# Preparing weight tiles ahead of two stage changes, and the identity matrix from DRAM, in a fused attention and ternary-FFN kernel on one core

## Chip, cores and metric

One NeuronCore of one Trainium2 chip. The metric is the device time of one execution in microseconds (us). The kernel before has a median of 1038.55 us over 3 runs.

## What is computed

```python
xn = layernorm(x)                                   # x: 4 batches x 512 tokens x 1024
q, k, v = split(xn @ Wqkv + bqkv)                   # 256 wide each
attn = softmax(q @ k.T / sqrt(256)) @ v @ Wo + bo
gate, up = (xn/128) @ w_gate.T, (xn/128) @ w_up.T   # 2752 wide; ternary weights with one scale
q8 = trunc(clip(silu(gate) * up * 128, -128, 127))
down = trunc(clip((q8 @ w_down.T) * 128, -128, 127))
out = x + attn + down                               # float32
```

## The kernel before

Everything is computed from float16 pairs: a float32 operand is split into a high part (the value divided by a unit and rounded to float16) and a low part (what is left). A product is then two or three float16 matmuls. Splitting one tile of weights is a chain over three engines: VectorE (DVE) takes the largest absolute value (`block_max`, L598; for the down weights `dn_max`, L908), GpSimd (POOL) takes the maximum over the partitions (`reduce_max`, L303), DVE makes the scales (`block_scales`, L610 to L621), ScalarE (ACT) writes the high part (`high`, L1006), DVE subtracts it (`part_error`, L627), ACT writes the low part (`low`, L1011) and adds up its absolute values (L1014), and POOL reduces these sums over the partitions to a flag `has_lo` (`low_parts`, L307). TensorE (PE) reads that flag into registers ahead of each weight tile and branches (`by_low_parts`): where every low part is zero, as it is with ternary weights, it jumps past a body of matmuls that includes the low parts to one that leaves them out. The last matmul of a tile waits until the next tile's parts and flag are made (`parts_made(following)`, `down_parts_made`).

Stages, in the order of PE:

- **Start.** POOL builds a 128x128 identity, PE runs 64 transposes of it as a warm-up (L447), then transposes the normalised batch 0 (L336) and makes its queries, keys (L347 on) and values.
- **Attention**, four batches in a loop of three; `batch(b)` on DVE and ACT handles batch b's softmax and batch b+1's projections. `copy_v` (L721) takes V out of PSUM; `attn_high`, `attn_low` (L1049, L749) split the attention output.
- **Gate/up.** A half tile, called tile 0 (`half_block`, 64 rows each of gate and up), whose four jobs (one for each 512 tokens) run amid the end of attention of batch 3, then 21 whole tiles of 128 rows each, two buffers (`par` 0 and 1, the tile number modulo 2). Tile 1 uses buffer 1, tile 21 (`NI`) buffer 1. A job is 16 matmuls (half tile) or 32 (whole tile), then silu on ACT, product and quantisation on DVE (`job_b`).
- **Down.** 8 tiles of 128 output features with 22 matmuls for each 512 tokens, plus 6 of the projection by Wo (L545). For tile 0 of these, the projections of all four batches come first.

Each engine runs its own instruction stream in the order in which the code below is written; semaphores order them. All loads are issued by SyncE (SP) in program order, so a load that waits holds back the ones written behind it. The buffers that matter here: `gu_in` holds the float32 gate/up tile that is being split; `dn_in` and `wo_in` lie over `xn` of batch 0, which PE reads until the first job of tile 21 is done. The weights of down tile 0 come in two pieces: 16/22 into `gu_in`, the rest into `dn_in`. POOL's stream is `reduce_max` and `low_parts` by turns (`for n in range(IT + HT)`), so the maximum of a tile follows the flag of the tile before.

## Time and profile before

| what | value |
|---|---|
| median of 3 runs | 1038.55 us (1036.76 to 1038.78) |
| the profiled execution | 1037.41 us, its span 1035.4 us |
| PE busy | 998.8 us, 96% of the span |
| DVE, ACT, POOL busy | 631.0, 508.5, 23.7 us |
| mean granted clock of PE | 0.992 of 2.4 GHz |

The span runs from the first to the last instruction in the trace; the 2.0 us between it and the execution's time lie around it. A busy PE has no more to give than its clock, so the time to look for is where PE stands idle or where its clock is granted at half.

### The profile page before, as it was taken

Reading aid. Unit: us, or ns where it says so; the run is one execution under the profiler, and the core shown is the slowest. Engines: PE = TensorE matmul, PEld = TensorE weight load, DVE = VectorE, ACT = ScalarE, POOL = GpSimd, SP = SyncE. Lnnn points to the kernel's source line nnn. Section 1 sums busy time; section 2 is a strip of 40 time slices with the busy share of each in tenths; the row PEclk is TensorE's granted clock in tenths of the full one; section 3 lists DMA queues with packets and bytes.
Section 4 is the critical chain, followed back from the end, with each engine's and each line's share of the span. In section 5 each row is a group of like instructions: output and inputs, shape, how many; then the busy total and the mean of one; then the engine's idle time right before and its main releaser. Section 6 shows DMA issues by size and latency. Waiting matters only on the chain.

```text
span 1035.4 us, 13514 instructions
## 1 busy us (share of the span) xinstructions
PE 998.8 (96%) x4864; PEld 478.2 (46%) x4864; DVE 631.0 (61%) x1193; ACT 508.5 (49%) x722; POOL 23.7 (2%) x71
## 2 busy tenths in 40 slices
PE   4999999998999999999999999999999979999997
PEld 4466565643444444444444444444444434444443
DVE  4865645365565555555555555565555587888865
ACT  2563436375444454455445554444445555555541
POOL 0000000000000000000000000000000000000000
PEclk9999999999999999999999999999999989999999
DMA  5220200000111111111111110011111244444421
GB/s 228 82 82 1 82 0 4 38 20 23 43 42 41 41 41 41 41 41 41 41 41 41 41 30 17 34 41 41 41 42 62 78 158 143 143 142 142 142 92 41
DMA packets 14586, 64.19 MB, mean 62 GB/s; under 512 B 1872, under 2 KB 3024, under 8 KB 9424
## 3 DMA queue, kind: packets, MB, share of 16 engines
q1 hardware_dynamic: 14544, 63.58, 17.2%
q8 instruction: 32, 0.52, 0.2%
q14 instruction: 10, 0.08, 0.0%
HBM read 55.19 MB, written 8.39 MB: 61 GB/s over the span
## 4 chain that ended last, share of the span: by engine, by line
PE 94%; issue 2%; ACT 2%; DVE 1%; POOL 0%; POOLq 0%
PE ps L489 28%; PE ps L494 28%; PE ps L570 15%; PE ps L545 4%; PE ps L366 2%; PE ps L368 2%; PE ps L370 2%; PE ps L393 2%; PE ps L414 2%; PE ps L379 1%; PE ps L383 1%; PE ps L381 1%; PE ps L336 1%; PE ps L447 1%; PE ps L347 1%
## 5 line engine op out<-in xcount | busy, mean ns | idle before, releaser
L489 PE MATMUL ps<-xn,gu_hi 128*128 128x512 f16 x1376 | 522.6, 380 | 5.7 <-issue 5.6
L494 PE MATMUL ps<-xn,gu_hi 128*128 128x512 f16 x1376 | 522.5, 380 | 0.0
L489 PEld LDWEIGHTS ps<-xn,gu_hi 128*128 128x128 f16 x1376 | 134.8, 98 | 170.0 <-issue 8.2
L494 PEld LDWEIGHTS ps<-xn,gu_hi 128*128 128x128 f16 x1376 | 134.8, 98 | 162.4 <-issue 1.2
L570 PE MATMUL ps<-act_q,xn 128*128 128x512 f16 x704 | 162.2, 382 | 7.1 <-issue 7.1
L860 DVE SCALAR_TENSOR_TENSOR sig<-ps,descale,sig 128x512 f32<-128x512 f32 x84 | 63.0, 750 | 150.3 <-ACT sig L1164 150.3
L1164 ACT ACTIVATE sig<-ps,descale 128x512 f32<-128x512 f32 x84 | 56.8, 677 | 155.0 <-PE ps L494 155.0
L570 PEld LDWEIGHTS ps<-act_q,xn 128*128 128x128 f16 x704 | 68.8, 98 | 101.5 <-issue 24.5
L1129 ACT ACTIVATE mag<-sig 128x512 f32<-128x512 f32 (+1 forms) x88 | 55.4, 629 | 90.0 <-DVE sig L860 87.6
L843 DVE TENSOR_SCALAR rnd<-mag 128x512 f32<-128x512 f32 (+1 forms) x120 | 51.0, 425 | 72.1 <-ACT mag L1129 71.8
L850 DVE SCALAR_TENSOR_TENSOR sgn<-tmp,sgn 128x512 f16<-128x512 f32 (+1 forms) x120 | 83.1, 692 | 4.1
L1006 ACT ACTIVATE gu_hi<-gu_in,to_unit 128x1024 f16<-128x1024 f32 (+1 forms) x44 | 47.3, 1122 | 48.4 <-DVE to_unit_n L621 48.4
L627 DVE SCALAR_TENSOR_TENSOR gu_in<-gu_hi,unit,gu_in 128x1024 f32<-128x1024 f16 (+1 forms) x44 | 53.5, 1257 | 25.1 <-ACT gu_hi L1006 25.1
L1129 ACT ACTIVATE mag<-ps,descale 128x512 f32<-128x512 f32 x32 | 21.9, 683 | 82.0 <-PE ps L545 81.6
L1132 ACT ACTIVATE sgn<-sig 128x512 f16<-128x512 f32 (+1 forms) x88 | 53.9, 613 | 0.0
L846 DVE TENSOR_SCALAR tmp<-rnd 128x512 f32<-128x512 f32 (+1 forms) x120 | 51.2, 427 | 4.1
L1011 ACT ACTIVATE gu_lo<-gu_in,to_unit_n 128x1024 f16<-128x1024 f32 (+1 forms) x44 | 49.4, 1122 | 7.4 <-DVE gu_in L627 7.4
L1014 ACT ACTIVATE gu_in<-gu_in,to_unit_n 128x1024 f32<-128x1024 f32 (+2 forms) x45 | 51.0, 1132 | 0.0
L598 DVE TENSOR_REDUCE wmax<-gu_in 128x2 f32<-128x2048 f32 (+1 forms) x22 | 49.1, 2234 | 2.4 <-issue 2.4
L545 PE MATMUL ps<-attn_t,xn 128*128 128x512 f16 x192 | 46.5, 381 | 0.0
L366 PE MATMUL ps<-xn,act_q 128*128 (+1 forms) x96 | 36.4, 379 | 0.4 <-DVE xn L696 0.4
L368 PE MATMUL ps<-xn,act_q 128*128 (+1 forms) x96 | 36.4, 379 | 0.0
(118 smaller groups left out, 925.3 us busy)
## 6 DMA issues: line engine op xcount, KB each, us to landing
gu_in<-w_gu SPq DMA_DIRECT2D x21, 1024.0 KB, 4.8
xn<-w_down SPq DMA_DIRECT2D x7, 1408.0 KB, 6.5
act_q<-x_tok SPq DMA_DIRECT2D x16, 512.0 KB, 6.0
xn<-x_feat SPq DMA_DIRECT2D x8, 1024.0 KB, 5.7
out<-gu_hi SPq DMA_DIRECT2D x16, 256.0 KB, 2.2
out<-gu_lo SPq DMA_DIRECT2D x16, 256.0 KB, 2.0
act_q<-w_qkv SPq DMA_DIRECT2D x3, 1024.0 KB, 11.5
gu_in<-w_down SPq DMA_DIRECT2D x1, 1024.0 KB, 4.8
```

The lines of the kernel that those rows point to most:

```text
L366: nc.tensor.matmul(ps[:, f, :], wqkv_hi[:, f, k, :], xpart(b, 0, k, 0, CH), start=(k == 0), stop=False)
L368: nc.tensor.matmul(ps[:, f, :], wqkv_hi[:, f, k, :], xpart(b, 1, k, 0, CH), start=False, stop=False)
L489: nc.tensor.matmul(dst, gu_hi[:, par, g, k, :], xn[:, c, 0, k, :], start=(k == 0), stop=False)
L494: mm = nc.tensor.matmul(dst, gu_hi[:, par, g, k, :], xn[:, c, 1, k, :], start=False, stop=(k == KT - 1))
L545: mm = nc.tensor.matmul(ps[:, 2 * c + 1, :], wo_parts[:, par, w_lo, d * P:(d + 1) * P], attn_t[:, a_lo, d, c * CH:(c + 1) * CH], start=(d ...
L570: mm = nc.tensor.matmul(dst, dn_hi[par][0:n, i, :], q, start=(i == 0 and not low), stop=(i == IT - 1))
L627: nc.vector.scalar_tensor_tensor(w, hi, scale, w, ALU.mult, ALU.subtract).then_inc(werr_ok, 1)
L850: nc.vector.scalar_tensor_tensor(sgn[0:n, buf, :], tmp[0:n], ONES_DOWN, sgn[0:n, buf, :], ALU.subtract, ALU.mult).then_inc(signed_ok, 1)
L860: nc.vector.scalar_tensor_tensor(sig[:, buf, :], ps[:, 2 * c + 1, :], descale[:, par, 1:2], sig[:, buf, :], ALU.mult, ALU.mult).then_inc(i ...
L1129: nc.scalar.activation(mag[0:n, buf, :], src, ACT.Abs, scale=scale).then_inc(mag_ok, 1)
L1132: nc.scalar.activation(sgn[0:n, buf, :], src, ACT.Sign, scale=scale).then_inc(sgn_ok, 1)
L1164: nc.scalar.activation(sig[:, buf, :], ps[:, 2 * c, :], ACT.Silu, scale=descale[:, par, 0:1]).then_inc(silu_ok, 1)
```

## The change

Four edits.

1. The identity comes from a new input array in DRAM by the first DMA of SP, ahead of the loads of x. POOL's two instructions for it go, and the constant `eps` is written by DVE.
2. Gate/up tile 1 is split earlier: DVE takes the maximum ahead of `copy_v(B - 1)`, makes the scales between its halves, and the errors behind it; ACT makes the high part behind `prob_t_high(B - 2)` and the low part ahead of `exps(B - 1)`.
3. The second piece of down tile 0's weights, and its Wo, go to the first buffer of `gu_hi` (`in_hi0`), which is free when the four jobs of gate/up tile 20 are done. So `dn_in` is free for down tile 1 at the end of tile 21's first job, and its load no longer waits for the low parts of down tile 0.
4. DVE takes the maximum of down tile 1 ahead of job 2 of tile 21, and its scales behind job 3; ACT makes the low parts of down tile 1 ahead of `job_c` 0 of down tile 0.

```diff
+        in_hi0 = gu_hi[:, 0, :, :, :].rearrange("p b k c -> p (b k c)").bitcast(F32)
         first_pieces = [(gu_in[:, :, :].rearrange("p a n -> p (a n)"), 0, FIRST),
-                        (dn_in[:, 0:DN - FIRST * P], FIRST, IT)]
+                        (in_hi0[:, 0:DN - FIRST * P], FIRST, IT)]
+        first_wo = in_hi0[:, DN - FIRST * P:DN - FIRST * P + DT * P]
...
+            sp.dma_start(ident[:, :], eye).then_inc(ident_ok, 16)
             load_x(0)
...
-            sp.wait_ge(gu_ready, NI * B + 1)
-            sp.dma_start(first_pieces[1][0], w_down[0][:, FIRST * P:DN]).then_inc(dn_in_ok, 16)
-            sp.dma_start(wo_in, w_o[0].rearrange("p d c -> p (d c)")).then_inc(wo_in_ok, 16)
+            sp.wait_ge(gu_ready, NI * B)
+            sp.dma_start(first_pieces[1][0], w_down[0][:, FIRST * P:DN]).then_inc(dn_second_ok, 16)
+            sp.dma_start(first_wo, w_o[0].rearrange("p d c -> p (d c)")).then_inc(wo_first_ok, 16)
             def load_down(h):
-                sp.wait_ge(lo_sum_ok, 2 * h + 2 * IT)
+                if isinstance(h, int) and h == 1:
+                    sp.wait_ge(gu_ready, NI * B + 1)
+                else:
+                    sp.wait_ge(lo_sum_ok, 2 * h + 2 * IT)
...
-            nc.gpsimd.memset(ident[:, :], 0.0).then_inc(ident0, 1)
-            nc.gpsimd.memset(eps[:, :], EPS).then_inc(eps_ok, 1)
-            pool.wait_ge(ident0, 1)
-            nc.gpsimd.affine_select(out=ident[:, :], in_=ident[:, :], compare_op=ALU.not_equal, fill=1.0,
-                                    base=0, pattern=[[-1, P]], channel_multiplier=1).then_inc(ident_ok, 1)
...
             batch(B - 2, more=False)
-            copy_v(B - 1)
+            gu_max(1, 1)
+            copy_v(B - 1, range(0, TT // 2))
+            gu_scales(1, 1)
+            copy_v(B - 1, range(TT // 2, TT))
+            gu_errors(1, 1)
             attn_low(B - 2)
             v_low(B - 1)
             row_maxima(B - 1, range(TT))
             exponent_biases(B - 1)
-            gu_max(1, 1)
             soft_normalise(B - 1)
-            gu_scales(1, 1)
...
             first_piece_max(0, dn_first_ok)
+            dn_max(0, 0, 16, first=True)
             job_b(NI, 1, 0)
-            dn_max(0, 0, 16, first=True)
             dn_scales(0, 0)
             job_b(NI, 1, 1)
-            dn_errors(0, 0, first_pieces)
+            dn_errors(0, 0, first_pieces, first_wo)
+            dn_max(1, 1, 16)
             job_b(NI, 1, 2)
             job_b(NI, 1, 3)
-            dn_max(1, 1, 32)
             dn_scales(1, 1)
...
                 prob_t_high(b)
+                if not more:
+                    gu_high(1, 1)
                 attn_high(b)
                 v_high(b + 1)
...
             batch(B - 2, more=False)
+            gu_low(1, 1)
             exps(B - 1)
...
             half_job(0)
             prob_t_high(B - 1)
-            gu_high(1, 1)
-            gu_low(1, 1, which=[0])
-            half_job(1, low_half=1)
+            half_job(1)
...
                 if not last:
                     dn_high(h + 1, 1 - par)
-                job_c(h, par, 0)
+                if not first:
+                    job_c(h, par, 0)
                 if not last:
                     wo_low(h + 1, 1 - par)
                     dn_low(h + 1, 1 - par)
-                for c in range(1, B):
+                for c in range(0 if first else 1, B):
                     job_c(h, par, c)
```

The head of POOL's stream, before; `ISA` at L299 and at the first L303 are configurations of the engine that stand ahead of an instruction of another kind, `gmax` and `has_lo` are outputs of the reductions over partitions.

```order
L296 MEMSET ident 128x128
L297 MEMSET eps 128x1
L299 ISA
L299 AFFINE_SELECT ident<-ident 128x128
L303 ISA
L303 ISA gmax<-wmax 128x2 x3
L312 ISA bias_max<-bias_col 128x2
L303 ISA gmax<-wmax 128x2
L307 ISA has_lo<-lo_sum 128x2
```
And after the change (line numbers are those of the changed file; L305 and L309 are the former L303 and L307):

```order
L301 UNCONDITIONAL_BRANCH
L305 ISA
L305 ISA gmax<-wmax 128x2 x3
L314 ISA bias_max<-bias_col 128x2
L305 ISA gmax<-wmax 128x2
L309 ISA has_lo<-lo_sum 128x2
```
The identity and one of the two configurations are gone, and POOL's first work is the reduction of the first maximum.

ACT at the end of attention, before, from `attn_high` of batch 2 (L1049) over the exponentials of batch 3 (L1036) and `half_job(0)` (L1139 to L1132) to the first low part of gate/up tile 1 (L1011):

```order
L1049 ACTIVATE attn_t<-ps 128x512 x2
L1031 ACTIVATE act_q<-act_q 128x1024
L1036 ACTIVATE act_q,row_sum<-ps,soft_bias,soft_scale 128x512 x4
L1139 ACT_TABLE_LOAD
L1139 ACTIVATE sig<-ps,descale 64x512
L1144 ACTIVATE mag<-ps,descale 64x512
L1129 ACTIVATE mag<-sig 64x512
L1132 ACTIVATE sgn<-sig 64x512
L1042 ACTIVATE act_q<-ps 128x4x128 x4
L1006 ACTIVATE gu_hi<-gu_in,to_unit 128x1024 x2
L1011 ACTIVATE gu_lo<-gu_in,to_unit_n 128x1024
```
And after, from `prob_t_high` of batch 2 (L1049) to `half_job(0)` (L1043 are the exponentials, L1013 the high part, L1018 and L1021 the low parts and their sums):

```order
L1049 ACTIVATE act_q<-ps 128x4x128 x4
L1013 ACTIVATE gu_hi<-gu_in,to_unit 128x1024 x2
L1056 ACTIVATE attn_t<-ps 128x512 x2
L1038 ACTIVATE act_q<-act_q 128x1024
L1018 ACTIVATE gu_lo<-gu_in,to_unit_n 128x1024
L1021 ACTIVATE gu_in,lo_sum<-gu_in,to_unit_n 128x1024
L1018 ACTIVATE gu_lo<-gu_in,to_unit_n 128x1024
L1021 ACTIVATE gu_in,lo_sum<-gu_in,to_unit_n 128x1024
L1043 ACTIVATE act_q,row_sum<-ps,soft_bias,soft_scale 128x512 x4
L1149 ACT_TABLE_LOAD
L1149 ACTIVATE sig<-ps,descale 64x512
```
The high part moved ahead of `attn_high` of batch 2, and both low parts ahead of the exponentials of batch 3.

DVE at the same place, before (L741 is `prob_t_low`, L598 the maximum of gate/up tile 1, L610 to L621 its scales):

```order
L741 TENSOR_TENSOR act_q<-ps,act_q 128x4x128 x4
L721 SCALAR_TENSOR_TENSOR act_q<-ps,rescale,act_q 128x256 x4
L749 SCALAR_TENSOR_TENSOR attn_t<-ps,attn_t 128x512 x2
L726 TENSOR_TENSOR act_q<-act_q 128x1024
L701 TENSOR_REDUCE neg_max<-ps 128x1 x4
L706 TENSOR_SCALAR soft_bias<-neg_max,soft_scale 128x4
L598 TENSOR_REDUCE wmax<-gu_in 128x2
L711 RECIPROCAL row_inv<-row_sum 128x4
L714 TENSOR_SCALAR act_q<-act_q,row_inv 128x512 x4
L610 TENSOR_SCALAR wtop<-gmax 128x2
```
And after (L600 is the maximum, L612 to L623 the scales, L629 the two errors, L723 `copy_v`, L751 `attn_low`):

```order
L743 TENSOR_TENSOR act_q<-ps,act_q 128x4x128 x4
L600 TENSOR_REDUCE wmax<-gu_in 128x2
L723 SCALAR_TENSOR_TENSOR act_q<-ps,rescale,act_q 128x256 x2
L612 TENSOR_SCALAR wtop<-gmax 128x2
L614 RECIPROCAL winv<-wtop 128x2
L615 TENSOR_SCALAR unit<-wtop 128x2
L616 TENSOR_SCALAR descale<-wtop 128x1
L618 TENSOR_SCALAR descale<-wtop 128x1
L622 TENSOR_SCALAR to_unit<-winv 128x2
L623 TENSOR_SCALAR to_unit_n<-winv 128x2
L723 SCALAR_TENSOR_TENSOR act_q<-ps,rescale,act_q 128x256 x2
L629 SCALAR_TENSOR_TENSOR gu_in<-gu_hi,unit,gu_in 128x1024 x2
```
The maximum stands ahead of all copies of V, the scales between their halves and the errors behind them.

ACT at the start of down tile 0, before, from the end of gate/up tile 21's job 3 (L1132 on `sig`): the high parts of down tile 1 (L1006), `job_c` 0 (L1129 and L1132 on `ps`), its low parts and their sums (L1011, L1014), and `job_c` 1.

```order
L1132 ACTIVATE sgn<-sig 128x512
L1006 ACTIVATE xn<-xn,to_unit 128x256
L1006 ACTIVATE xn<-xn,to_unit 128x1408 x2
L1129 ACTIVATE mag<-ps,descale 128x512
L1132 ACTIVATE sgn<-ps,descale 128x512
L1011 ACTIVATE xn<-xn,to_unit_n 128x256
L1011 ACTIVATE xn<-xn,to_unit_n 128x1408
L1014 ACTIVATE xn,lo_sum<-xn,to_unit_n 128x1408
L1011 ACTIVATE xn<-xn,to_unit_n 128x1408
L1014 ACTIVATE xn,lo_sum<-xn,to_unit_n 128x1408
L1129 ACTIVATE mag<-ps,descale 128x512
L1132 ACTIVATE sgn<-ps,descale 128x512
```
And after:

```order
L1142 ACTIVATE sgn<-sig 128x512
L1013 ACTIVATE xn<-xn,to_unit 128x256
L1013 ACTIVATE xn<-xn,to_unit 128x1408 x2
L1018 ACTIVATE xn<-xn,to_unit_n 128x256
L1018 ACTIVATE xn<-xn,to_unit_n 128x1408
L1021 ACTIVATE xn,lo_sum<-xn,to_unit_n 128x1408
L1018 ACTIVATE xn<-xn,to_unit_n 128x1408
L1021 ACTIVATE xn,lo_sum<-xn,to_unit_n 128x1408
L1139 ACTIVATE mag<-ps,descale 128x512
L1142 ACTIVATE sgn<-ps,descale 128x512
```
`job_c` 0 of down tile 0 moved behind the low parts of down tile 1.

## Rows read from the trace of the kernel before

**Rows 1.** Timeline of PE at four places: start, us, instruction [idle before it <- releaser]

```profile
11.96 8.91 PE L447 MATMUL ps<-ident 128*128 128x128 f32 x64 [11.96 <-POOL ident L299]
...
237.04 0.39 PE L489 MATMUL ps<-xn,gu_hi 128*128 128x512 f16 x1 [4.88 <-issue]
...
294.66 0.39 PE L489 MATMUL ps<-xn,gu_hi 128*128 128x512 f16 x1 [0.50 <-issue]
...
851.49 2.31 PE L570 MATMUL ps<-act_q,xn 128*128 128x512 f16 x5 [5.87 <-issue]
```

**Rows 2.** Busy time by stretch: stretch, length, each engine busy (instructions), granted PE clock, DMA share, GB/s

```profile
29.00:33.00 4.00, 3.90 (x11) 1.47 (x12) 4.00 (x3) 2.12 (x3) 0.00 (x0) 0.57 0.88 281
237.00:241.00 4.00, 3.96 (x11) 1.52 (x12) 3.20 (x7) 1.15 (x2) 0.00 (x0) 0.57 0.01 4
241.00:245.00 4.00, 4.00 (x21) 1.76 (x18) 1.46 (x1) 0.00 (x0) 0.36 (x1) 1.00 0.00 0
851.40:855.40 4.00, 3.91 (x10) 1.43 (x11) 3.80 (x13) 0.91 (x2) 0.36 (x1) 0.53 0.02 4
```

**Rows 3.** Timeline of POOL: flags of gate/up tiles 1, 3, down tiles 1, 2

```profile
230.16 0.36 POOL L307 PARTITION_ALL_REDUCE has_lo<-lo_sum  x1 [16.12 <-ACT gu_in L1014]
...
285.51 0.36 POOL L307 PARTITION_ALL_REDUCE has_lo<-lo_sum  x1 [12.08 <-ACT gu_in L1014]
...
843.08 0.36 POOL L307 PARTITION_ALL_REDUCE has_lo<-lo_sum  x1 [11.31 <-ACT xn L1014]
...
867.21 0.36 POOL L307 PARTITION_ALL_REDUCE has_lo<-lo_sum  x1 [13.81 <-ACT xn L1014]
```

**Rows 4.** DMA queue of instructions, 232.2 to 237 and 290 to 294.7: packets, MB, share

```profile
q8 instruction: 1, 0.02, 1.3%
...
q8 instruction: 1, 0.02, 1.4%
```

**Rows 5.** Timeline of the start, all engines

```profile
0.73 1.81 SPq L227 DMA_DIRECT2D act_q<-x_tok  x4
...
4.03 2.54 DVE L669 BATCH_NORM_STATS2 stats<-act_q 128x6 f32<-128x512 f32 x4 [4.03 <-DMA act_q<-x_tok]
...
11.62 0.28 POOL L299 TENSOR_SCALAR_AFFINE_SELECT ident<-ident 128x128 f32<-128x128 f32 x1 [10.65 <-issue]
...
13.72 2.28 DVE L598 TENSOR_REDUCE wmax<-act_q 128x2 f32<-128x2048 f32 x1
...
21.30 0.37 POOL L303 PARTITION_ALL_REDUCE gmax<-wmax  x1 [9.40 <-issue]
...
23.12 1.22 DVE L696 TENSOR_TENSOR xn<-ps,xn 128x1024 f16<-128x1024 f32 x1 [7.12 <-ACT xn L1003]
```

**Rows 6.** Timelines of DVE and ACT at the end of attention

```profile
194.36 0.88 DVE L721 SCALAR_TENSOR_TENSOR act_q<-ps,rescale,act_q 128x256 f32<-128x256 f32 x2 [2.42 <-PE ps L383]
199.60 0.88 DVE L721 SCALAR_TENSOR_TENSOR act_q<-ps,rescale,act_q 128x256 f32<-128x256 f32 x2 [4.37 <-PE ps L383]
...
202.19 0.60 ACT L1049 ACTIVATE attn_t<-ps 128x512 f16<-128x512 f32 x1 [11.42 <-PE ps L414]
...
211.43 0.78 ACT L1036 ACTIVATE act_q<-ps,soft_bias,soft_scale 128x512 f32<-128x512 f32 x1 [5.11 <-DVE soft_bias L706]
```

**Rows 7.** Gate/up tile 1's errors (DVE), high and low parts (ACT): busy by stretch

```profile
220.90:230.20 9.30, 2.46 (x2) 6.76 (x8) 1.00 0.00 0
```

**Rows 8.** Timelines of SP, DVE and ACT around down tiles 0 and 1

```profile
799.45 0.34 SPq L251 DMA_DIRECT2D xn<-w_down  x1
...
818.33 0.75 DVE L860 SCALAR_TENSOR_TENSOR sig<-ps,descale,sig 128x512 f32<-128x512 f32 x1 [3.70 <-ACT sig L1164]
...
827.90 3.08 DVE L908 TENSOR_REDUCE wmax<-xn 128x1 f32<-128x2816 f32 x1 [1.91 <-DMA xn<-w_down]
...
832.59 3.23 ACT L1006 ACTIVATE xn<-xn,to_unit 128x256 f16<-128x256 f32 x3 [8.05 <-DVE to_unit_n L621]
```

**Rows 9.** DMA issues of the page: KB each, us from issue to landing

```profile
xn<-w_down SPq DMA_DIRECT2D x7, 1408.0 KB, 6.5
```

More of the change, by code:

```diff
@@ L43, with build @@
 ACT_Q = 128.0
-def build(nc, x_tok, x_feat, w_qkv, b_qk, b_v, w_gu, w_gu_last, w_down, w_o, b_o, out):
+def build(nc, eye, x_tok, x_feat, w_qkv, b_qk, b_v, w_gu, w_gu_last, w_down, w_o, b_o, out):
     TOK, H = x_tok.shape
@@ L715, in soft_normalise, with copy_v @@
                                             ALU.mult, ALU.mult).then_inc(prob_ok, 1)
-            def copy_v(b):
-                for t in range(TT):
+            def copy_v(b, tiles=range(TT)):
+                for t in tiles:
                     if t % 2 == 0:
@@ L780, in value_scales @@
                 nc.vector.tensor_scalar(bv, bv, per_value[:, 2:3], None, ALU.mult).then_inc(rescale_ok, 1)
+            nc.vector.memset(eps[:, :], EPS).then_inc(eps_ok, 1)
             normalise(0, first=True)
@@ L908, in dn_max @@
                     nc.vector.tensor_reduce(wmax[:, 1 - par, 0:1], dn_in, AX_X, ALU.max, apply_absolute_value=True)
-                dve.wait_ge(wo_in_ok, count)
-                nc.vector.tensor_reduce(wmax[:, 1 - par, 1:2], wo_in, AX_X, ALU.max,
+                if first:
+                    dve.wait_ge(wo_first_ok, 16)
+                else:
+                    dve.wait_ge(wo_in_ok, count)
+                nc.vector.tensor_reduce(wmax[:, 1 - par, 1:2], first_wo if first else wo_in, AX_X, ALU.max,
                                         apply_absolute_value=True).then_inc(wmax_ok, 1)
@@ L914, in dn_scales, with dn_errors @@
                 block_scales(h + (QKV + IT), 1 - par, par, False, DN_VALUE, 1.0 / W_UNIT, value_unit[:, 2:3])
-            def dn_errors(h, par, places=pieces):
-                part_error(3 * h + (2 * (QKV + IT) + 1), wo_parts[:, par, 0, :], unit[:, par, 1:2], wo_in)
+            def dn_errors(h, par, places=pieces, wo=wo_in):
+                part_error(3 * h + (2 * (QKV + IT) + 1), wo_parts[:, par, 0, :], unit[:, par, 1:2], wo)
                 for g, (w, lo, hi) in enumerate(places):
@@ L1063, in gu_high, with gu_low @@
                     high(w, to_unit[:, par, g:g + 1], hi)
-            def gu_low(n, par, half=False, which=(0, 1)):
-                for g in which:
+            def gu_low(n, par, half=False):
+                for g in range(2):
                     w, lo = gu_views(g, par, half, gu_lo)
@@ L1145, in half_job @@
                                      scale=descale[HALF:P, 0, 1:2]).then_inc(silu_ok, 1)
-                if low_half is not None:
-                    gu_low(1, 1, which=[low_half])
                 act.wait_ge(inter_ok, j + 1)
@@ L1183, in dn_views, with dn_high @@
                 return w, dst[par][:, lo:hi, :].rearrange("p i c -> p (i c)")
-            def dn_high(h, par, places=pieces):
+            def dn_high(h, par, places=pieces, wo=wo_in):
                 act.wait_ge(scales_ok, h + (QKV + IT + 1))
-                high(wo_in, to_unit[:, par, 1:2], wo_parts[:, par, 0, :])
+                high(wo, to_unit[:, par, 1:2], wo_parts[:, par, 0, :])
                 for piece in places:
@@ L1190, in dn_high, with wo_low @@
                     high(w, to_unit[:, par, 0:1], hi)
-            def wo_low(h, par):
-                low(3 * h + (2 * (QKV + IT) + 1), wo_in, to_unit_n[:, par, 1:2], wo_parts[:, par, 1, :])
+            def wo_low(h, par, wo=wo_in):
+                low(3 * h + (2 * (QKV + IT) + 1), wo, to_unit_n[:, par, 1:2], wo_parts[:, par, 1, :])
             def dn_low(h, par, which=(0, 1), places=pieces):
@@ L1203, in _ @@
             job_b(NI, 1, 1)
-            dn_high(0, 0, first_pieces)
-            wo_low(0, 0)
+            dn_high(0, 0, first_pieces, first_wo)
+            wo_low(0, 0, first_wo)
             dn_low(0, 0, [0], first_pieces)
@@ L1220, in job_c, with tile_c @@
                 magnitude_sign(j, buf, P, ps[:, 2 * c, :], descale[:, par, 0:1], used, count)
-            def tile_c(h, par, last=False):
+            def tile_c(h, par, first=False, last=False):
                 if not last:
                     dn_high(h + 1, 1 - par)
-                job_c(h, par, 0)
+                if not first:
+                    job_c(h, par, 0)
                 if not last:
@@ L1229, in tile_c @@
                     dn_low(h + 1, 1 - par)
-                for c in range(1, B):
+                for c in range(0 if first else 1, B):
                     job_c(h, par, c)
-            tile_c(0, 0)
+            tile_c(0, 0, first=True)
             with act.Fori(0, (HT - 1 - 1) // 2) as pair:
@@ L1269 @@
     arrays = {
+        "eye": np.eye(P, dtype=x.dtype),
         "x_tok": x,
```

14 lines of the change are left out of this document (7 added, 7 removed).

## The prediction

> **What bounds the kernel now.** PE is busy 96% of the span, so I looked for its idle time first: the chain of waits, then the timeline of PE wherever the chain leaves it. Three gaps carry nearly all of it [rows 1]. PE's first instruction, the warm-up, starts only at 11.96 us and waits for the identity from POOL; the first matmul of gate/up tile 1 starts at 237.04 after 4.88 us of idle time; the first matmul of down tile 1 starts at 851.49 after 5.87 us. Then I read the clock by stretches [rows 2]: behind the second and third gap the granted clock is 0.57 and 0.53 over 4 us, so part of that time runs at 1.2 instead of 2.4 GHz, and 11 and 10 matmuls are done where the following 4 us at full clock hold 18 weight loads, one for each matmul. At 4.0/18 = 0.22 us a matmul, that is 7 and 8 matmuls lost: 1.5 and 1.8 us. The clock fell behind each of the two gaps, and also at 29 us.
>
> The two late gaps have no named releaser ("issue"), so the question is what PE's instruction stream was doing. POOL's timeline answers it [rows 3]. The flag of gate/up tile 1 is written at 230.16 + 0.36 = 230.52; the tile before ends on PE at 237.04 - 4.88 = 232.16, only 1.6 us later. Down tile 1's flag is there at 843.44, and PE runs dry at 851.49 - 5.87 = 845.62, 2.2 us later. Gate/up tile 3's flag comes at 285.87, 8.3 us before PE ends tile 2 at 294.16, and there the gap is 0.50 [rows 1]. So a flag that is early enough lets the instruction stream run ahead of the matmuls: it passes the wait, reads the flag, branches, and gets the code behind the branch while the matmuls in front of it still run.
>
> A page speaks against this reading, so I weighed it. In both the 4.88 us gap and the stretch with the 0.50 us gap, one packet of 16 to 20 KB goes over the queue for instructions [rows 4]: code is loaded in either, and the gap is ten times shorter where the flag was early. The Trainium skill (Runtime: NRT & Kernel Launch, Instruction fetch mechanics) says that a taken branch to code outside of what is held forces a load of it before execution goes on, a stall of its own. By that rule alone both gaps would stay; the rows agree that code is loaded, and not that the load must show.
>
> **The change, part by part.**
>
> *Start.* Today POOL needs 10.65 us from its last memset to the affine select (11.62), and another 9.40 until the reduction of the first maximum (21.30), though that maximum was ready at 13.72 + 2.28 = 16.00 [rows 5]. In the order after the change, one of the two configurations that stand ahead of these is gone, with the select. The identity is now 64 KB, first in SP's queue. The first 512 KB tile of x, issued at 0.73, is used at 4.03; I take at most 4.0 us for the identity. The warm-up's 8.91 us [rows 1] then end by 12.9 at the latest. What does the start wait for then? SP issues one load more ahead of x: 1.81/4 = 0.45 us later for all of x. The DVE maximum thus ends at 16.45, and the first low part of x (L696), today at 23.12 behind warm-up, transposes and ACT, can start there: 23.12 - 16.45 = 6.67 us earlier. POOL is ready with one configuration at about 11.6 in place of 21.30, so the first maximum can be reduced at 16.45 too. Everything behind L696 is a chain of the same durations. I take 6.6 us. Upper bound 7.1 (no delay of x). Lower bound: if POOL does not reduce before 21.30 all the same, the scales come at about 21.8, where today they follow the end of L696 at 24.34: 2.5 us. `eps` on DVE is one tiny memset in front of a wait for x (4.03), so it costs nothing; without that cover it would be below 0.1 us.
>
> *Gate/up tile 1.* The moved pieces must fit into idle time of engines on whose results attention hangs. DVE is idle 2.42 us from 191.94 to 194.36, waiting for V [rows 6]; the maximum, of the form that takes 2.28 us in [rows 5], fits. The scales go into the 4.37 us before 199.60. Errors (2.46 us [rows 7]) start when the second copies end, 200.48, and end at 202.9, just as `attn_low` gets its first input (202.19 + 0.60). ACT is idle 11.42 us before 202.19 and 5.11 us before 211.43. High and low parts together take 6.76 us [rows 7]; the high part lies in the first gap, the low part, at most 4.6 us of them, in the second. All nine instructions thus cost nothing; without the cover each late microsecond would delay the scores' softmax or V by as much. The load of `gu_in` for tile 1 is asked for when the half tile's low parts are done, well before. The flag is then there at about 211.3 in place of 230.52, some 21 us before PE ends the half tile. The gap shrinks from 4.88 to what an early flag leaves, 0.50 in the one row; I take 0.4 (bounds 0 and 1). The clock then has no reason to fall: 1.5 us. Term: 4.9 - 0.4 + 1.5 = 6.0, bounds 5.4 and 6.4.
>
> *Down tile 1.* Its load leaves at 799.45 (the end of tile 21's first job, where the second piece of tile 0 leaves today [rows 8]) and lands some 6.5 us later [rows 9], 806. DVE's maximum, 3.08 us, and the one for Wo go into the 3.70 us of idle time before 818.33 [rows 8], with little to spare: a fraction of a microsecond for job 2, which PE's projections wait for only later. POOL reduces this maximum after tile 0's flag, because its stream alternates; that still precedes the end of job 3 on DVE at 827.90 - 1.91 = 825.99. Then come the scales, taken as 0.8 us (0 to 1.6: today 1.6 us pass from the end of L908, 830.98, to ACT's start at 832.59, with the maximum of Wo and POOL's reduction among them). ACT starts the high parts at about 826.8 in place of 832.59. Today the flag is there 843.44 - 832.59 = 10.85 us behind that start, with `job_c` 0 between; this moves behind, which takes about one more microsecond out. So the flag is there at 836.5 to 837.7, 8 to 9 us before PE runs dry at 845.62: as early as gate/up tile 3's. The gap goes from 5.87 to about 0.8 (0 to 2: the load of down tile 2 and the first stores now fall on this branch). With 1.8 us of clock: 5.9 - 0.8 + 1.8 = 6.9, bounds 5.7 and 7.7. The second piece and Wo of tile 0 leave at about 792.2 instead of 799.45, so moving their maximum ahead of job 0 costs DVE no wait.
>
> What is late next is down tile 2. Its flag comes 867.57 - 843.44 = 24.1 us behind that of tile 1 [rows 3], so about 861 after the change, and PE reaches it about one tile (25 us) behind the end of tile 0: 871. That is again 8 us or more.
>
> *Sum.* 6.6 + 6.0 + 6.9 = 19.5 us. Against the profiled execution, 1037.4, that gives 1017.9; against the median, 1038.55, 1019.0. I forecast the middle, 1018.4.
>
> **The rivals.**
>
> *POOL stays late at the start.* The one remaining configuration could cost what both cost, or be bound by something else. Against it: each wait of about 10 us follows a configuration of its own. Term 2.5 instead of 6.6: 1022.5.
>
> *The code load stays on the path* (the page's rule). Earlier flags then bring nothing in the two late gaps; only the start gains: 1038 - 6.6 = 1031.4. For it: code is loaded in both gaps. Against: the same packet behind an early flag left 0.50 us.
>
> *Down tile 2 turns late.* If its load, issued behind the first store, and DVE's backlog put its flag 3 us later than reckoned, the gap there is 2 to 3 us plus up to 1.8 of clock: 1022.
>
> *Slower: the clock at the start.* The warm-up now ends some 9 us earlier than before, against 6.6 for the first dense matmuls, so PE idles more between them, and at 29 us the clock already falls to 0.57 over 4 us. If it stayed at half, each microsecond of full-rate matmuls would cost another; past 19.5 us of them the kernel is slower than before. Through the queries, keys and values of batch 0 (about 31 us of matmuls) it would be 1018.4 + 31 = 1049. Against it: at all three places the clock was back within 4 us.
>
> **How the numbers follow.** Forecast as worked out, 0.76; POOL late 0.08; down tile 2 late 0.06; code load 0.06; slower 0.02; other 0.02 of either sign. The likeliest gives 1018.4. Its own bounds are 6.6 (+0.5, -0), 6.0 (+0.4, -0.6), 6.9 (+0.8, -1.2): 1016.5 to 1020.5, with about one microsecond of spread between runs on either side; up to the POOL and tile 2 cases that makes 1015.3 to 1022.6. A difference under 0.2% (2 us) can't be told from none here. Faster 0.95, within 0.2% 0.02, slower 0.03.
>
> **What would show it.** Warm-up from about 3 to 4 us, the first POOL reduction near 16.5, L696 near 16.5, the first dense matmul near 22.5. Gate/up tile 1's flag about 20 us before PE gets there, a gap under 1 us and no half clock. Down tile 1's flag 8 us ahead, a gap under 2 us. It is wrong if a gap of 4 us or more stands at either branch though its flag was early, if the first reduction stays near 21, or if idle time of like size appears ahead of down tile 2.

## The result, and the profile after

The changed kernel runs in 1020.07 us (median of 4 runs, 1018.45 to 1020.43), the kernel before in 1037.65 us (4 runs): a ratio of 0.982 [0.9805, 0.9834]; all runs of the one lie below all runs of the other. The forecast was 1018.4 us (1015.3 to 1022.6). The total is near it, but one of its three terms is not: the gap at down tile 1 is still there. The profiled execution has a span of 1018.3 us against 1035.4, 17.1 us less; the forecast sum was 19.5.

The waits of PE in the profile after, largest first (line: total us, times, longest), show what is left. "issue" means that PE stood idle and no wait on another engine or on data ended just then.

```profile
PE ps L572 <- issue: 4.3, 2, 4.0
...
PE ps L449 <- DMA ident<-eye: 2.8, 1, 2.8
...
PE ps L491 <- issue: 1.2, 3, 0.5
```

L572 are the down matmuls (L570 before), L491 the gate/up matmuls (L489), L449 the warm-up. The wait of 11.96 us and that of 4.88 us [rows 1] are 2.8 and at most 0.5; that of 5.87 us is still 4.0.

**The start.** Timeline of all engines, after, where [rows 5] and the first of [rows 1] were:

```profile
0.73 0.38 SPq L232 DMA_DIRECT2D ident<-eye  x1
...
2.77 9.00 PE L449 MATMUL ps<-ident 128*128 128x128 f32 x64 [2.77 <-DMA ident<-eye]
...
13.81 2.28 DVE L600 TENSOR_REDUCE wmax<-act_q 128x2 f32<-128x2048 f32 x1
...
16.01 1.21 DVE L698 TENSOR_TENSOR xn<-ps,xn 128x1024 f16<-128x1024 f32 x1
16.18 0.36 POOL L305 PARTITION_ALL_REDUCE gmax<-wmax  x1 [15.75 <-DVE wmax L600]
...
21.98 1.90 PE L349 MATMUL ps<-xn,act_q 128*128 128x512 f16 x8 [1.76 <-ACT xn L1010]
```

POOL now waits for the maximum itself and reduces it at 16.18 instead of 21.30. The first low part of x starts at 16.01 instead of 23.12, which is 7.1 us. The first eight dense matmuls take 1.90 us. Before, the same eight did not run at full clock:

```profile
29.11 3.58 PE L347 MATMUL ps<-xn,act_q 128*128 128x512 f16 x8 [1.76 <-ACT xn L1003]
```

That row is PE's timeline before; 3.58 - 1.90 = 1.7 us more. Together 8.8 us.

**The flags.** POOL's timeline after (the first line is the maximum of gate/up weights ahead of the half tile, then the flags of gate/up tiles 1 and 3, then of down tiles 1 and 2, as in [rows 3]):

```profile
165.28 0.36 POOL L305 PARTITION_ALL_REDUCE gmax<-wmax  x1 [131.32 <-DVE wmax L600]
...
201.94 0.36 POOL L309 PARTITION_ALL_REDUCE has_lo<-lo_sum  x1 [16.17 <-ACT gu_in L1021]
...
270.22 0.36 POOL L309 PARTITION_ALL_REDUCE has_lo<-lo_sum  x1 [12.11 <-ACT gu_in L1021]
...
820.96 0.36 POOL L309 PARTITION_ALL_REDUCE has_lo<-lo_sum  x1 [13.35 <-ACT xn L1021]
...
850.46 0.36 POOL L309 PARTITION_ALL_REDUCE has_lo<-lo_sum  x1 [14.41 <-ACT xn L1021]
```

The first of these stood at 174.09 before:

```profile
174.09 0.36 POOL L303 PARTITION_ALL_REDUCE gmax<-wmax  x1 [133.00 <-DVE wmax L598]
```

This gives the account of the span. The start is worth 174.09 - 165.28 = 8.8. At the flag of gate/up tile 3, behind the second gap, the gain is 285.51 - 270.22 = 15.3, so gate/up tile 1 is worth 6.5. At the end it is 17.1, so all that follows is worth 1.8, where 6.9 was forecast.

**The two gaps.** PE's timeline after, at gate/up tile 1 and at down tile 1 (the line ahead of a gap shows when PE ran dry, that is, when its last matmul ended):

```profile
222.74 0.38 PE L496 MATMUL ps<-xn,gu_hi 128*128 128x512 f16 x1
223.41 0.39 PE L491 MATMUL ps<-xn,gu_hi 128*128 128x512 f16 x1 [0.29 <-issue]
...
825.71 4.15 PE L572 MATMUL ps<-act_q,xn 128*128 128x512 f16 x18
833.86 3.59 PE L572 MATMUL ps<-act_q,xn 128*128 128x512 f16 x8 [3.99 <-issue]
```

Down tile 1's flag was there at 820.96 + 0.36 = 821.32, and PE ran dry at 829.86, 8.5 us later. The flag was as early as forecast, and the gap stayed all the same. The clock fell behind it, as before, here in both stretches from 831.5 to 840; at gate/up tile 1 and in the first dense matmuls of this execution it did not (busy time by stretch after, columns as in [rows 2]):

```profile
21.00:25.00 4.00, 3.02 (x14) 1.39 (x15) 4.00 (x4) 3.00 (x4) 0.00 (x0) 1.00 0.75 236
223.40:227.40 4.00, 3.99 (x19) 1.88 (x20) 2.07 (x4) 2.27 (x4) 0.00 (x0) 1.00 0.02 4
831.50:836.00 4.50, 2.14 (x6) 0.77 (x7) 3.81 (x3) 0.00 (x0) 0.31 (x1) 0.61 0.31 111
836.00:840.00 4.00, 4.00 (x12) 1.47 (x11) 3.70 (x15) 2.86 (x3) 0.05 (x1) 0.58 0.01 2
```

**What the branch takes.** The row that explains it is that of the branch itself (L482 before, L484 after), on PE's sequencer. Columns: shortest/median/longest in ns, then the start in us. Before, at gate/up tiles 1 and 3 and at down tile 1:

```profile
L482 PEldq COMPARE_BRANCH  x1: 5444/5444/5444, 231.5 to 231.5; - x1
...
L482 PEldq COMPARE_BRANCH  x1: 3459/3459/3459, 291.0 to 291.0; - x1
...
L482 PEldq COMPARE_BRANCH  x1: 6591/6591/6591, 844.6 to 844.6; - x1
```

After, at the half tile, at gate/up tile 1, and at down tiles 0 and 1:

```profile
L484 PEldq COMPARE_BRANCH  x1: 359/359/359, 200.0 to 200.0; - x1
...
L484 PEldq COMPARE_BRANCH  x1: 3437/3437/3437, 219.9 to 219.9; - x1
...
L484 PEldq COMPARE_BRANCH  x1: 322/322/322, 809.2 to 809.2; - x1
...
L484 PEldq COMPARE_BRANCH  x1: 6811/6811/6811, 826.8 to 826.8; - x1
```

The same instruction takes 0.3 us, 3.4 us or 5.4 to 6.8 us. In the table below stands how long before PE ran dry each of the long ones began: its head start. With a flag that comes late it begins 0.7 to 1.0 us ahead; with an early flag about 3.2 us ahead, whether the flag was 8 or 21 us early. The gap is what is left of the branch, and some tenths of a microsecond:

| branch | takes | begins before PE is dry | left | gap |
|---|---|---|---|---|
| before, gate/up tile 1 | 5.44 | 232.16 - 231.5 = 0.7 | 4.8 | 4.88 |
| before, gate/up tile 3 | 3.46 | 294.16 - 291.0 = 3.2 | 0.3 | 0.50 |
| before, down tile 1 | 6.59 | 845.62 - 844.6 = 1.0 | 5.6 | 5.87 |
| after, gate/up tile 1 | 3.44 | 223.12 - 219.9 = 3.2 | 0.2 | 0.29 |
| after, down tile 1 | 6.81 | 829.86 - 826.8 = 3.1 | 3.7 | 3.99 |

So at gate/up tile 1 the change did two things: the branch began 2.5 us further ahead, and it took 2.0 us less. At down tile 1 it did only the first. What kept that branch long? The loads on SP's queue after say what was in flight when it began at 826.8:

```profile
824.23 0.34 SPq L275 DMA_DIRECT2D out<-gu_hi  x1
824.62 0.43 SPq L264 DMA_DIRECT2D xn<-w_down  x1
```

That is the first store of down tile 0, and behind it the 1.4 MB load of down tile 2, which stands behind the store on SP. Its buffer was free with the low parts of down tile 1, at about 820.9, as its departure at 820.88 in e4 below shows. The load landed at 832.16, after 7.5 us, where the page of the profile gives the loads of down weights a median of 6.5. The DMA queues during the branch, 826.8 to 831 and 831 to 832 (packets, MB, share of 16 engines):

```profile
q1 hardware_dynamic: 168, 1.20, 92.7%
...
q1 hardware_dynamic: 189, 0.31, 82.1%
q8 instruction: 1, 0.02, 5.8%
```

The one packet of instructions comes behind 4.2 us in which data alone moved. Such a packet goes with every long branch: in all fourteen traces the branches on a flag that take 2.6 us or more have one of 16 KB each while they run, and of those of 0.4 us or less only one has any, of 8 KB. The theory for the experiments is therefore that a weight load in flight delays the load of the code behind the branch. The rivals are that the branch at down tiles costs this much in any case, and that the store is what delays it.

### The profile page after: what moved, and what is told of

Its sections match the earlier page's. It is cut to its first block, busy times and chain, and to the rows that moved or that the text cites. A ratio compares the mean times of both kernels' runs of the same rounds, so it can differ in the third digit from the quotient of the medians.

```text
span 1018.3 us, 13510 instructions
## 1 busy us (share of the span) xinstructions
PE 996.1 (98%) x4864; PEld 477.7 (47%) x4864; DVE 630.5 (62%) x1194; ACT 508.6 (50%) x722; POOL 23.2 (2%) x68
## 4 chain that ended last, share of the span: by engine, by line
PE 95%; DVE 2%; ACT 1%; issue 1%; DMA 0%; SPq 0%; ACTq 0%
PE ps L491 29%; PE ps L496 29%; PE ps L572 16%; PE ps L547 4%; PE ps L368 2%; PE ps L416 2%; PE ps L372 2%; PE ps L370 2%; PE ps L395 2%; PE ps L381 1%; PE ps L383 1%; PE ps L385 1%; PE ps L338 1%; PE ps L349 1%; PE ps L358 1%; PE ps L353 1%
## 5 line engine op out<-in xcount | busy, mean ns | idle before, releaser
L491 PE MATMUL ps<-xn,gu_hi 128*128 128x512 f16 x1376 | 521.5, 379 | 1.2 <-issue 1.2
L491 PEld LDWEIGHTS ps<-xn,gu_hi 128*128 128x128 f16 x1376 | 134.6, 98 | 164.6 <-issue 2.6
L572 PE MATMUL ps<-act_q,xn 128*128 128x512 f16 x704 | 163.0, 384 | 4.3 <-issue 4.3
L572 PEld LDWEIGHTS ps<-act_q,xn 128*128 128x128 f16 x704 | 68.9, 98 | 99.5 <-issue 22.9
L1139 ACT ACTIVATE mag<-sig 128x512 f32<-128x512 f32 (+1 forms) x88 | 55.4, 629 | 91.0 <-DVE sig L865 87.6
L1013 ACT ACTIVATE gu_hi<-gu_in,to_unit 128x1024 f16<-128x1024 f32 (+1 forms) x44 | 47.3, 1121 | 53.5 <-DVE to_unit_n L623 53.5
L629 DVE SCALAR_TENSOR_TENSOR gu_in<-gu_hi,unit,gu_in 128x1024 f32<-128x1024 f16 (+1 forms) x44 | 53.5, 1257 | 25.1 <-ACT gu_hi L1013 25.1
L1139 ACT ACTIVATE mag<-ps,descale 128x512 f32<-128x512 f32 x32 | 21.9, 684 | 87.3 <-PE ps L547 81.8
L1018 ACT ACTIVATE gu_lo<-gu_in,to_unit_n 128x1024 f16<-128x1024 f32 (+1 forms) x44 | 49.3, 1121 | 6.5 <-DVE gu_in L629 6.5
L1021 ACT ACTIVATE gu_in<-gu_in,to_unit_n 128x1024 f32<-128x1024 f32 (+2 forms) x45 | 51.0, 1133 | 0.0
L600 DVE TENSOR_REDUCE wmax<-gu_in 128x2 f32<-128x2048 f32 (+1 forms) x22 | 49.1, 2233 | 2.4 <-issue 2.4
```

The costliest lines, as they stand in the source:

```text
L491: nc.tensor.matmul(dst, gu_hi[:, par, g, k, :], xn[:, c, 0, k, :], start=(k == 0), stop=False)
L572: mm = nc.tensor.matmul(dst, dn_hi[par][0:n, i, :], q, start=(i == 0 and not low), stop=(i == IT - 1))
L629: nc.vector.scalar_tensor_tensor(w, hi, scale, w, ALU.mult, ALU.subtract).then_inc(werr_ok, 1)
L1139: nc.scalar.activation(mag[0:n, buf, :], src, ACT.Abs, scale=scale).then_inc(mag_ok, 1)
```

## The experiments

**One part at a time** (e1 to e3). The first is the kernel before with the identity from DRAM alone.

```diff
+            sp.dma_start(ident[:, :], eye).then_inc(ident_ok, 16)
             load_x(0)
...
-            nc.gpsimd.affine_select(out=ident[:, :], in_=ident[:, :], compare_op=ALU.not_equal, fill=1.0,
-                                    base=0, pattern=[[-1, P]], channel_multiplier=1).then_inc(ident_ok, 1)
```

> The kernel before with the identity from DRAM alone. If the start carries 8.8 us of the gain, as the distance between the two traces at the first maximum of the gate/up weights says (174.09 against 165.28), the time falls by 8 to 9 us, and the two late gaps keep 4.9 and 5.9 us. If part of that distance hangs on the other edits, it falls by the 6.6 us of the forecast or less.

Measured: 1030.17 us against 1037.58, ratio 0.9926 [0.9909, 0.9943], or 7.4 us, less than the 8 to 9 us expected. The issue waits of 4.9 and 5.9 us are unchanged. In this profile the first gate/up maximum stands at 166.48, 7.6 us before the 174.09 of the kernel before, and the granted clock was 0.50 from 18 to 24 us. So the 8.8 us of the profile after hold a clock that another execution with the same start did not get.

The second is the kernel before with the pieces of gate/up tile 1 moved and nothing else.

```diff
-            copy_v(B - 1)
+            gu_max(1, 1)
+            copy_v(B - 1, range(0, TT // 2))
+            gu_scales(1, 1)
+            copy_v(B - 1, range(TT // 2, TT))
+            gu_errors(1, 1)
...
+            gu_low(1, 1)
             exps(B - 1)
```

> The kernel before with gate/up tile 1 split earlier, alone. If the early flag is what closes this gap, the gap goes from 4.88 to about 0.3, no half clock follows there, and the time falls by 6 to 6.5 us. If the gap was a load of code that stays, the time stays within 1 us.

Measured: 1030.66 us, ratio 0.9935 [0.9919, 0.9952], or 6.9 us. The longest issue wait in gate/up is 0.7, that of the down tiles 6.1. The early flag closes the gap, as expected, and the gain is slightly above the 6 to 6.5 us.

The third is the kernel before with the two edits on the down tiles alone.

```diff
-            sp.wait_ge(gu_ready, NI * B + 1)
+            sp.wait_ge(gu_ready, NI * B)
-            sp.dma_start(first_pieces[1][0], w_down[0][:, FIRST * P:DN]).then_inc(dn_in_ok, 16)
+            sp.dma_start(first_pieces[1][0], w_down[0][:, FIRST * P:DN]).then_inc(dn_second_ok, 16)
...
-            dn_max(1, 1, 32)
             dn_scales(1, 1)
```

> The kernel before with the edits for down tiles 0 and 1 alone. If the load of the code behind the branch stands behind the weight load of down tile 2 and the first store in the DMA queues, the flag comes some 8 us early, the gap is still about 4.0 us, the half clock still follows, and the time falls by 1 to 2 us. If the early flag had closed the gap and only the other two edits spoil it, the gap is under 1 us and the time falls by 6 to 7 us.

Measured: 1035.15 us, ratio 0.9972 [0.9959, 0.9984], or 2.4 us, slightly above the 1 to 2 us expected. The branch of down tile 1 takes 6.53 us here too and the gap is 3.7. The three parts alone give 7.4 + 6.9 + 2.4 = 16.7 us, all together 17.6: they add up, and the down part is the one that is small.

**The load of down tile 2 out of the way** (e4). The changed kernel, with that load ahead of the store on SP.

```diff
-                store(h, par, [0])
-                load_down(h + 2)
+                if isinstance(h, int) and h == 0:
+                    load_down(h + 2)
+                    store(h, par, [0])
+                else:
+                    store(h, par, [0])
+                    load_down(h + 2)
```

> The changed kernel with one step moved: SP issues the load of down tile 2 ahead of the first store of down tile 0, so some 3.5 us earlier (at 820.9 in place of 824.6). If the load of code waits for these data in the queues, it is served near the end of them, about 827.5 in place of 831.2; the branch takes 3.4 to 4.5 us in place of 6.8, the gap falls from 4.0 to between 0.3 and 1.3, no or less half clock follows, and the time is 3 to 6 us below the changed kernel's. If the gap is a wait for data or for a semaphore, it stays at 4.0 and so does the time.

Measured: 1014.92 us, ratio 0.978 [0.9765, 0.9795]. The load leaves at 820.88, the branch takes 3.37 us, and the gap is 0.53 (the branch, and PE's timeline, in this kernel):

```profile
L488 PEldq COMPARE_BRANCH  x1: 3371/3371/3371, 826.7 to 826.7; - x1
```

```profile
825.70 4.15 PE L576 MATMUL ps<-act_q,xn 128*128 128x512 f16 x18
830.39 5.02 PE L576 MATMUL ps<-act_q,xn 128*128 128x512 f16 x22 [0.53 <-issue]
```

The packet of instructions now comes within the first 1.3 us of the branch, beside data that takes a third of the DMA engines (queues of this kernel from 826.7 to 828):

```profile
q1 hardware_dynamic: 104, 0.16, 31.9%
q8 instruction: 1, 0.02, 4.5%
```

So the first rival is out: this branch does not cost 6.8 us in any case. The store, which leaves at 824.21 here, does not make it long either.

**The load held until tile 1 has begun** (e5). The same place kept quiet from the other side.

```diff
                     sp.wait_ge(lo_sum_ok, 2 * h + 2 * IT)
+                    if isinstance(h, int) and h == 2:
+                        sp.wait_ge(dn_ready, B + 1)
```

> The changed kernel with the load of down tile 2 held until the first chunk of down tile 1 is done on TensorE, so that nothing but two small stores is on the DMA queues at the branch to down tile 1. If the load of code waits for the weight load, the branch takes 3.4 to 4 us, the gap ahead of tile 1 falls from 4.0 to under 1 us and no half clock follows there. The price comes one tile later: the load lands near 842.5, the flag of tile 2 near 860, TensorE is there at about 855, so a gap of 5 to 10 us ahead of tile 2, and the time ends 1 to 5 us above the changed kernel's. If the gap at tile 1 is a wait for data, it stays at 4.0 and the loss at tile 2 comes on top.

Measured: 1023.97 us, ratio 0.9848 [0.9831, 0.9865]. The branch takes 3.55 us and the gap is 0.70, as the theory has it, but the load now leaves at 838.85 and tile 2 is late. PE's timeline and its clock there:

```profile
861.83 0.61 PE L549 MATMUL ps<-attn_t,xn 128*128 128x512 f16 x1 [4.52 <-POOL has_lo L311]
863.32 7.58 PE L574 MATMUL ps<-act_q,xn 128*128 128x512 f16 x22 [0.88 <-ACT sgn L1144]
```

```profile
865.00:868.50 3.50, 3.50 (x10) 1.30 (x9) 2.82 (x6) 0.38 (x1) 0.00 (x0) 0.50 0.85 313
868.50:872.00 3.50, 3.50 (x17) 1.43 (x16) 2.12 (x1) 0.00 (x0) 0.00 (x0) 1.00 0.26 93
```

A gap of 4.5 us at a named releaser, under the 5 to 10 us expected, takes the place of one of 4.0 us. With the 0.88 us behind it and the 0.70 at tile 1 the gaps come to 6.1 us, 2.1 more. The clock costs about the same: it is at 1.2 GHz for 6.8 us, both here and at the gap of the changed kernel.

**A load put into the quiet branch** (e6). If a load in flight is the cause, it must work at gate/up tile 1 as well. The load of gate/up tile 2 is held until it falls there.

```diff
+            load_gu(1)
+            sp.wait_ge(inter_ok, 3)
+            with sp.Fori(2, IT) as n:
+                load_gu(n)
```

> The changed kernel with the load of gate/up tile 2 (1 MB) held back by some 16 us, so that it leaves near 218.1 and is in flight from about 219.2 to 222.6, over the branch to gate/up tile 1 at 219.9. The flag and all data of tile 1 are as early as before. If loads on the queues delay the load of code, the branch takes 5 to 5.5 us in place of 3.4, the gap ahead of tile 1 grows from 0.3 to about 2 us, the clock may fall to half behind it, and the time rises by 2 to 4 us. If only late flags or data make such gaps, the gap stays at 0.3 and the time with it.

Measured: 1021.47 us, ratio 0.9832 [0.9816, 0.9849]. The load leaves at 217.34, 1.5 us ahead of the branch. The branch goes from 3.44 to 4.97 us and the gap from 0.29 to 1.83 (the branch, and PE's timeline):

```profile
L488 PEldq COMPARE_BRANCH  x1: 4973/4973/4973, 218.9 to 218.9; - x1
```

```profile
223.89 0.39 PE L495 MATMUL ps<-xn,gu_hi 128*128 128x512 f16 x1 [1.83 <-issue]
```

The branch and the gap came as expected, the time did not: the 1.5 us are seen in the gap, but the 2 to 4 us expected are not in the time, whose interval overlaps that of the changed kernel. The clock behind this gap stayed at 1.00.

**No branch at down tiles 1 to 7** (e7). This kernel leaves out the case in which a down weight has low parts.

```diff
-                by_low_parts(par, jobs)
+                if first:
+                    by_low_parts(par, jobs)
+                else:
+                    jobs(False)
```

> The changed kernel without the branch in down tiles 1 to 7, which always run the matmuls without the low parts (left out: the case of low parts that are not zero). All loads, flags and waits stay. If the gap is the branch's load of code, the gap ahead of down tile 1 is under 0.5 us, no half clock follows, and the time is 4 to 6 us below the changed kernel's. If the gap is a wait for data or a semaphore, it stays at 4.0.

Measured: 1014.18 us, ratio 0.9756 [0.974, 0.9773]. There is no issue wait at the down matmuls at all, as expected of a gap that is the branch's own. All of the branches of these tiles are thus worth about what e4 has already won; its interval overlaps this one.

**The store, or the load?** (e8) The load leaves about when it did, and the store behind it.

```diff
-                store(h, par, [0])
-                load_down(h + 2)
+                if isinstance(h, int) and h == 0:
+                    sp.wait_ge(out_ok, 1)
+                    load_down(h + 2)
+                    store(h, par, [0])
```

> The changed kernel with the first store of down tile 0 behind the load of down tile 2, which leaves when it did before (near 824.3, held by the same semaphore as the store was). If the weight load is what the code waits for, the gap stays at 3.5 to 4.0 and the time within 1 us of the changed kernel's. If the store alone is in the way, the gap falls below 1 us and the time by 4 to 6 us, as with the load moved ahead.

Measured: 1021.95 us, ratio 0.9832 [0.9816, 0.9849]. The load leaves at 825.88, 2.5 us ahead of the branch (2.2 in the changed kernel, 5.8 in e4), and the store at 826.73. With the order of e4, but the load as late as in the changed kernel, the gap is back, a little above the 3.5 to 4.0 us expected:

```profile
L489 PEldq COMPARE_BRANCH  x1: 6971/6971/6971, 828.4 to 828.4; - x1
```

```profile
835.68 1.89 PE L577 MATMUL ps<-act_q,xn 128*128 128x512 f16 x4 [4.16 <-issue]
```

So it is the time of the load against the branch, not the store and not the order on SP as such.

**The start filled with transposes** (e9), on top of e4, so that PE would not idle between the warm-up and the first dense matmuls.

```diff
-WARM_UP = 64
+WARM_UP = 72
+FILL = (0, 14, 4, 12)
...
+                    if first:
+                        for _ in range(FILL[t]):
+                            nc.tensor.transpose(ps[:, 7, 0:P], ident[:, :], ident[:, :])
```

> The kernel with the load ahead of the store (the changed kernel, one step moved), and in addition 8 more warm-up transposes and 30 idle ones between the transposes of batch 0 and ahead of its first matmuls, where TensorE waits 1.5, 2.1, 0.7 and 1.8 us. Some executions of the changed kernel and its variants show the clock at half for 6.8 to 10.2 us of this stretch, some none. If it falls because TensorE stands idle there, no execution shows it with the gaps filled, and the median is 1 to 3 us below the same kernel without the filling. If the fall has another cause, the time stays, or rises by the 0.5 us or so that a filling transpose can be in the way.

Measured: 1023.28 us, ratio 0.9848 [0.9829, 0.9867], 7.7 us more than e4 on the same chip (e10 below). This expectation missed. The clock at the start is full, but there are two new gaps, at the half tile and at down tile 0, where no edit was made (PE's timeline, and the branches of those two):

```profile
203.46 0.39 PE L499 MATMUL ps<-xn,gu_hi 128*128 128x512 f16 x1 [2.16 <-issue]
...
816.91 7.46 PE L580 MATMUL ps<-act_q,xn 128*128 128x512 f16 x25 [3.90 <-issue]
```

```profile
L492 PEldq COMPARE_BRANCH  x1: 3683/3683/3683, 199.7 to 199.7; - x1
...
L492 PEldq COMPARE_BRANCH  x1: 4800/4800/4800, 812.0 to 812.0; - x1
```

In the changed kernel and in e4 these two take 0.36 and 0.32 us. The branch of gate/up tile 20 went from 0.33 to 3.63 us as well, and the one of gate/up tile 2 from 1.19 to 0.33. The 38 added transposes are the only difference from e4. Either their number moves the code behind them, so that other branches have to load code, or the filling itself does harm; e12 tells the two apart.

**The same two kernels again** (e10 is e4, e11 the changed kernel), on one chip with e9.

> The same kernel as the one with the load ahead of the store, once more, on the chip of the filled start and of the changed kernel: 3 to 6 us below the changed kernel, gap ahead of down tile 1 under 1 us; if the gap were a wait for data, no difference.

> The changed kernel once more on the same chip, for the two before it: some 17 to 18 us below the kernel before, gap ahead of down tile 1 about 4 us. If the clock at the start varies between executions, its granted clock there may differ from that of the first profile, at full speed throughout.

Measured: 1015.57 us, ratio 0.9779 [0.9762, 0.9797], and 1020.2 us, ratio 0.9832 [0.9814, 0.9849]. The early load is worth 4.6 us on one chip, and the gap of 3.9 stands in a second profile of the changed kernel. The clock at the start differed between the two profiles of e4, though the kernel is the same. First e10, then e4, by stretches:

```profile
18.00:22.00 4.00, 2.16 (x10) 1.70 (x10) 3.91 (x4) 3.88 (x5) 0.00 (x0) 0.60 0.05 14
22.00:26.00 4.00, 4.00 (x11) 1.41 (x10) 3.68 (x3) 1.87 (x2) 0.23 (x1) 0.55 0.94 367
```

```profile
18.00:22.00 4.00, 1.53 (x11) 1.09 (x12) 3.91 (x4) 4.00 (x5) 0.00 (x0) 1.00 0.27 78
22.00:26.00 4.00, 4.00 (x20) 1.84 (x19) 3.59 (x3) 1.55 (x2) 0.32 (x1) 1.00 0.86 302
```

PE did not get there in the same way: the 64 transposes of the warm-up took 10.0 us in e10 and 8.6 in e4, and PE then waited 0.2 and 1.6 us. Which of this matters for the clock the runs do not show. In e10 the first gate/up maximum stands at 167.01, in e4 at 164.84.

**Filled, with the number of instructions kept** (e12). The fills of e9 are taken from the warm-up's 64, which starts later instead.

```diff
-WARM_UP = 64
+FILL = (0, 14, 4, 12)
+WARM_UP = 64 - sum(FILL)
...
             pe.wait_ge(ident_ok, 16)
+            pe.wait_ge(stats_ok, 1)
```

> The kernel with the load ahead of the store and with the same 30 filling transposes at the start as in the filled one, but with the warm-up cut from 64 to 34 transposes (and held until the first statistics of x are there), so that the number of TensorE's instructions ahead of each later branch is that of the kernel without filling. If the filled start lost its time because its added instructions moved the code behind each branch against the pieces in which it is loaded, the gaps of 2.2 us ahead of the half tile and 3.9 us ahead of down tile 0 are gone, no gap behind the start is over 1 us, the clock at the start does not fall to half, and the time is 0 to 2 us below the kernel without filling (ratio to the kernel before 0.976 to 0.978). If the filling itself made those gaps, they stay and the ratio is near 0.985 again.

Measured: 1015.34 us (1014.7 to 1015.73), ratio 0.9774 [0.976, 0.9787]. The two new gaps are gone: no issue wait is over 1.0 us, and the same branches are long as in e4. Ahead of the half tile's branch the traces hold 2549 instructions of PE in e4, 2550 in e12 and 2625 in e9 (each transpose is a weight load and a matmul). The loss of e9 came with the count of instructions, not with the filling. The clock was full in this profile, but the time can't be told from e4's, so whether the fills bring anything stays open. e4 and e12 are both faster than the kernel before and the changed one.

## Why the prediction was right, and where it was wrong

**What bounds the kernel.** That PE's three gaps carry the time held: closing one and most of another gave 15.3 us.

**Start, forecast 6.6, measured 8.8.** The warm-up (2.77), the first reduction (16.18), the first low part (16.01) and the first dense matmul (21.98) all stand within 0.6 us of where they were forecast. The delay of x by 0.45 us did not show: the first maximum starts at 13.81 against 13.72, so the upper bound of 7.1 was the right value. The other 1.7 us are clock that I left out, and here they are luck: the clock at this place was full in one profile of e4 and half in the other. Where it was at half, as before, the start is worth 7.6 us (e1, first gate/up maximum at 166.48) and 7.1 us (e10, 167.01); the part alone measured 7.4 in time.

**Gate/up tile 1, forecast 6.0, measured 6.5** (6.9 alone, e2). The flag comes 20.8 us ahead of PE (21 forecast), the gap is 0.29 (0.4 forecast) and the clock stays up. No cover failed on DVE or ACT: the longest wait of PE for them within attention is 0.6 us in both profiles. But part of the reason was another than I gave. An earlier flag alone would not have done it. The branch also took 2.0 us less; the load of gate/up tile 2, issued at 230.24 and so running during the branch before, now left at 202.02 and had landed at 206.72. With that load put back 1.5 of these 2.0 us return, and the gap is 1.83 (e6).

**Down tile 1, forecast 6.9, measured 1.8.** This is the step that failed: "The gap goes from 5.87 to about 0.8 (0 to 2: the load of down tile 2 and the first stores now fall on this branch)". The flag was 8.5 us early, as forecast; the gap was 3.99, twice the upper bound and at the 4 us that I had set as a sign of being wrong, and the 1.8 us of clock did not come back either. I had named the load that falls on the branch and priced it from gate/up tile 3, whose 0.50 us gap belongs to a branch without a load beside it. The trace of before held the price: the branches of 5.44 and 6.59 us at gate/up tile 1 and down tile 1, next to 3.46 at tile 3. With a head start of 3.2 us, as tile 3 shows, 6.59 leaves 3.4 us. I read the gaps and not the branch in them. e4 moved the load away and recovered 4.6 us (on one chip); e8 put it back with the other order and lost them again. With e4 the down part comes to 1.8 (from the profiles) + 4.6 (from the times) = 6.4, within the bounds of 5.7 and 7.7.

**The rivals.** POOL did not stay late. The code load (0.06) is the one that was half right: at gate/up tile 1 the load of code is still there (3.44 us) and hidden, at down tile 1 it shows. The Trainium skill (Runtime: NRT & Kernel Launch, Instruction fetch mechanics) says that code comes in blocks of 16 KiB, and that a taken branch to a block that is not held must wait for it. The trace agrees: one packet of 0.02 MB goes with a long branch, and e9 shows branches turning long when instructions are added ahead of them. My mistake was to weigh the rule against the early flag as if one of them had to be wrong. The stall is there in both; the flag only gives it a head start of 3.2 us. Down tile 2 did not turn late: its flag is there at 850.82, and of the 4.3 us of issue waits at the down matmuls all but 0.3 are the gap at tile 1. The slower case by the clock did not come; the longest stretch at half clock seen at the start, in the profile of e7, is 10 us, and that execution still took 1015.78.

**Sum.** +2.2 at the start (1.7 of it that clock), +0.5 at gate/up tile 1 and -5.1 at down tile 1 are -2.4 against the 19.5. The total was close by luck: the first two errors hid half of the third.

**What stays open.** Why the instruction stream gets no more than about 3.2 us ahead however early the flag is, and in what order the DMA engines serve a packet of instructions amid a load. The runs show both effects and not their inside. Nor do they show what sets the clock at the start, which differed between executions of one kernel.

## What to carry to other kernels

Where the profile says "issue" at a branch, read the duration of the branch itself, subtract the head start that the stream has where the flag is early, and look at which transfers are in flight while it runs; an early flag hides only the head start. A load that becomes free at the same event as the branch should be sent early enough to land before it, not at it. Adding or removing instructions anywhere ahead can make other branches load code, so compare the waits at all branches, not only where the edit is.
